# The later half's norm and K ahead of the first half's splitting, and half of the placings on GpSimd's queue

### What is the reference?

```python
x = x + causal_attention(ln(x))            # stage "a"
x = x + ternary_ffn(ln(x))
x = x + relative_position_attention(ln(x)) # stage POS, 16 heads of 8, keys 512
...
# POS, for each head h of 16:
Q, K, V = (ln(x) @ W.T + b for W, b in (...))
scores = (Q @ K.T + einsum('bhid,ijd->bhij', Q, rel_emb)) / sqrt(8)
out = softmax(scores) @ V
x = x + out @ Wo.T + bo
...
x = x + ternary_ffn(ln(x))
x = x + full_attention(ln(x)[:, :64])      # stage FULL
x = x + routed_adapters(ln(x))
x = x + window_attention(ln(x))            # stage WINDOW
x = x + routed_adapters(ln(x))
```

### Which lines change?

The hand-written list in place of `stagger` lets the later half's norm (VectorE) come before the first half's `mid` and `low` pieces. The later half's projections and its K spreads come before the first half's placings. `q_out` of both halves moves behind the later half's Q placings, beside the first unit. The eight small `relclip` steps on VectorE move from this stretch to slot 15 of stage "a". In all three attention stages the placings of head group 1 are issued by GpSimd's queue, those of head group 0 still by SyncE's.

```diff
-              15: [("tern", 1, 1), ("tern", 1, 2)] + feed[1][1:4]}
+              15: [("tern", 1, 1), ("tern", 1, 2)] + feed[1][1:4] + [("relclip", n) for n in range(RELCLIP)]}
...
-    later = [e for p in parts[1:] for e in ahead[p] if e[0] in ("spread_q", "place_q", "q_out")]
-    ahead = [[e for e in c if e not in later] for c in ahead]
-    ahead[0] = ahead[0][6:]
-    order.some(stagger(1, *ahead))
-    order.some([("qh_make", 0, 0), ("qh_make", 0, 1)] + [("relclip", n) for n in range(RELCLIP)]
-               + [("qh_make", 1, 0), ("qh_make", 1, 1)])
+    order.some([("turnx", 0)] + [e for e in ahead[1] if e[0] in ("norm_a", "norm_b", "rstd", "newton", "normalise")])
+    spreads = {(what, p): [(f"spread_{what}", POS, p, part) for part in range(3)] for what in "kq" for p in parts}
+    order.some([("proj_k", POS, 0), spreads["k", 0][0], ("proj_q", POS, 0), spreads["q", 0][0], ("turnx", 1), ("mid", POS, 0), spreads["k", 0][1],
+                spreads["q", 0][1], ("proj_k", POS, 1), ("low", POS, 0), spreads["k", 0][2], spreads["q", 0][2], ("proj_q", POS, 1),
+                spreads["k", 1][0], ("mid", POS, 1), spreads["k", 1][1], ("low", POS, 1), spreads["k", 1][2], ("proj_v", POS, 0),
+                ("place_k", POS, 0, 0), ("place_q", POS, 0, 0), ("qh_make", 0, 0), ("qh_make", 0, 1), ("proj_v", POS, 1), ("place_k", POS, 1, 0),
+                ("place_k", POS, 0, 1), ("place_q", POS, 0, 1), ("place_k", POS, 1, 1), ("qh_make", 1, 0), ("qh_make", 1, 1)])
+    later = [*spreads["q", 1], ("place_q", POS, 1, 0), ("place_q", POS, 1, 1), ("q_out", 0), ("q_out", 1)]
...
         def place(engine, what, a, p, hg):
-            if p == 0 and hg == 0:
+            if p == 0:
                 engine.wait_ge(prep_pool, 1 if a == POS else 2)
-            if hg == 0:
-                engine.wait_ge(spread[what, p], 16 * 3 * (a + 1))
+            engine.wait_ge(spread[what, p], 16 * 3 * (a + 1))
...
+        def placing(engine, group):
+            def place_k(ev, a, p, hg):
+                if hg == group:
+                    place(engine, "k", a, p, hg)
+            def place_q(ev, a, p, hg):
+                if hg == group:
+                    place(engine, "q", a, p, hg)
+            return {"place_k": place_k, "place_q": place_q}
...
-            walk({"load": load, "spread_k": spread_k, "spread_q": spread_q, "place_k": place_k, "place_q": place_q, "q_out":
-                  q_out, "qh_load": qh_load, "store": store})
+            walk({"load": load, "spread_k": spread_k, "spread_q": spread_q, "q_out": q_out, "qh_load": qh_load, "store": store,
+                  **placing(sp, 0)})
...
-            walk({"prep": prep, "qh_mask": qh_mask})
+            walk({"prep": prep, "qh_mask": qh_mask, **placing(pool, 1)})
```

More of the change, by code:

```diff
@@ L687, in spread_q @@
                 spread_out(sp, ev, "q", a, p, part)
[L689 to L693, removed]
             def q_out(ev, p):
```

### Where does the old version spend its time?

How to read it: one execution, slowest core, us unless ns; L and a number is a source line. 1 busy time by engine, 2 the same in 40 slices (tenths; PEclk the granted TensorE clock), 3 DMA queues, 4 the chain that set the end, 5 groups by cost and what they waited for, 6 DMA issues and landing times.

```text
span 390.0 us, 9403 instructions; the slowest of 8 cores (382.3 to 390.0 us)
## 1 busy us (share of the span) xinstructions
PE 316.8 (81%) x3894; PEld 262.3 (67%) x3894; DVE 235.9 (60%) x624; ACT 152.7 (39%) x358; POOL 33.5 (9%) x33
## 2 busy tenths in 40 slices
PE   8598663999999999976837989897877649996875
PEld 6476553899999988854735767775666536774754
DVE  5676454465445554753346888896447638985536
ACT  1325220144333434442112666666561304555560
POOL 9100000078304000000000000000000000000000
PEclk9899868799999999996586999999998688999998
DMA  6800046504013000002012000000000264000000
GB/s 163 295 1 2 20 116 153 146 21 110 3 40 71 2 2 2 3 14 68 2 22 59 3 3 2 2 3 0 3 2 0 82 158 89 3 2 2 2 0 29
DMA packets 12777, 16.53 MB, mean 42 GB/s; under 512 B 1408, under 2 KB 10496, under 8 KB 12224
## 3 DMA queue, kind: packets, MB, share of 16 engines
q1 hardware_dynamic: 12736, 15.93, 16.1%
HBM read 11.54 MB, written 4.39 MB: 41 GB/s over the span
## 4 chain that ended last, share of the span: by engine, by line
PE 62%; ACT 14%; DVE 11%; DMA 6%; issue 4%; SPq 2%; ACTq 0%; DVEq 0%
PE SB L894 10%; PE MB L1007 9%; PE SB L927 8%; PE SB L865 6%; ACT PT L1130 5%; PE SB L877 4%; ACT sq L1207 4%; DMA slots_k<-K 3%; PE TB L917 2%; PE SB L948 2%; DVE MX L1293 2%; PE SB L869 2%; DVE nt L1346 2%; PE SB L1056 1%; PE MB L785 1%
## 5 line engine op out<-in xcount | busy, mean ns | idle before, releaser
L1130 ACT ACTIVATE PT<-SB 128x512 f32<-128x512 f32 x156 | 84.8, 594 | 103.4 <-PE SB L927 103.3
L1293 DVE TENSOR_REDUCE MX<-SB 128x128 bf16<-128x512 f32 (+3 forms) x122 | 100.3, 825 | 24.1 <-PE SB L865 11.1
L1301 DVE TENSOR_REDUCE NM<-TB 128x2 bf16<-128x256 bf16 (+2 forms) x83 | 38.8, 468 | 37.5 <-PE TB L917 37.2
L927 PE MATMUL SB<-negident_b,NM 128*128 128x256 bf16 (+1 forms) x372 | 49.8, 262 | 3.6 <-DVE NM L1301 3.5
L865 PE MATMUL SB<-QO,KO 128*128 128x128 bf16 x368 | 35.5, 232 | 16.4 <-DMA KO<-slots_k 6.3
L894 PE MATMUL SB<-QH,W 128*128 128x128 f32 x320 | 48.7, 290 | 0.0
L865 PEld LDWEIGHTS SB<-QO,KO 128*128 128x128 bf16 x368 | 23.8, 103 | 29.2 <-issue 16.1
L894 PEld LDWEIGHTS SB<-QH,W 128*128 128x128 f32 x320 | 41.3, 196 | 0.0
L1007 PE MATMUL MB<-PT,VO 128*16 128x128 f32 x1120 | 38.4, 278 | 2.2 <-issue 0.8
L927 PEld LDWEIGHTS SB<-negident_b,NM 128*128 128x128 bf16 x372 | 31.5, 100 | 9.8 <-DVE NM L1301 5.6
L877 PE MATMUL SB<-QP,KP 128*128 128x64 bf16 x512 | 28.9, 196 | 5.9 <-DMA KP<-slots_k 5.9
(11 more groups left out here) (210 smaller groups left out, 420.4 us busy)
## 6 DMA issues: line engine op xcount, KB each, us to landing
QH<-q_scratch SPq DMA_DIRECT2D x3, 1024.0 KB, 8.2
W<-packed_dram SPq DMA_DIRECT2D x1, 1874.0 KB, 10.2
PT<-packed_dram SPq DMA_DIRECT2D x1, 968.5 KB, 7.5
W<-packed_dram SPq DMA_DIRECT2D x1, 932.0 KB, 4.7
slots_k<-K SPq DMA_DIRECT2D x4, 192.0 KB, 3.2
slots_q<-Q SPq DMA_DIRECT2D x4, 192.0 KB, 2.8
KP<-slots_k SPq DMA_DIRECT2D x8, 96.0 KB
QP<-slots_q SPq DMA_DIRECT2D x8, 96.0 KB
```

The source lines that it names most:

```text
L927: ins = pe.matmul(dst, NM[:, r, i:i + 1].broadcast_to([P, P]), negident_b[:, :].unsqueeze(1).broadcast_to([P, reps, P]), start=False, stop ...
L1130: act.activation(probs(a, 2 * it + hg)[:, t, h0:h0 + nh, i0:i0 + ni], slots(a, r)[:, t, :, :], ACT.Exp, scale=8.0 ** -0.5).then_inc(draine ...
L1293: ins = dve.tensor_reduce(dst, src, AX.X, ALU.max)
L1301: dve.tensor_reduce(NM[:, r, 0:q], TB[:, 0:P * q].rearrange("p (q j) -> p q j", q=q), AX.X, ALU.max).then_inc(rowmax_ready, 1)
```

### What were the times without the change?

| | before |
|---|---|
| time, median of 3 runs | 393.52 us |
| the profiled execution | 391.8 us |
| its span, slowest core (core 5) | 390.0 us |
| TensorE matmul busy | 316.8 us, 81% |
| VectorE busy | 235.9 us, 60% |
| ScalarE busy | 152.7 us, 39% |
| GpSimd busy | 33.5 us, 9% |
| matmul in the chain that ended last | 62% |
| transfers in that chain | 6% |
| ... of these slots_k<-K | 3% |

### Did it help?

Run time stayed within half a per cent, down by 0.43%.

The changed kernel takes 390.12 us (median of 20 runs, 387.29 to 393.08), the kernel before, run beside it, 392.12 us. The ratio is 0.9957, with a 95% interval of 0.9939 to 0.9976. The kernel before took 407.6 and 407.5 us in two of its 20 runs, in a slower state of the chip, and the ratios in this document compare fast runs alone, so they are not the quotients of the medians. By the ratio the change saves 1.7 us (0.0043 of 392.12), a quarter of the 6.6 us that were forecast, and it lies inside 2%. The median lies just inside the forecast range of 382.0 to 390.5.

The account below looks back on a forecast made before the run. The prediction took the later half's K on its way to the first score matmul as the bound. An earlier start (6.4), minus clip work (0.3), plus clock (0.5) gave 6.6 us off about 392.5: 386.0 us, range 382.0 to 390.5.

Parts of the forecast that it names:

- What bounds the start: First score matmul: bound by the way of the later half's K to it, not an engine; TensorE waits 5.93 us.
- How far the K moves up: Later half's last K piece: under way at 59.14 before, issued near 54 after the change.
- the 2.4 to 3 us of the forecast: Later half's last K piece: time to land after its issue near 54, ahead of its placing.
- The price of the placing: Later half's K placing ahead of the first score: 2.63 us as before, plus 0.5 us of issue.
- the 0.4 us of an issue: Later stages, placings split over two queues: nothing that ends a wait gets shorter by more than this.
- its slower rival: Strongest way to slower, about 396 us: includes GpSimd's slower issuing costing the other stages 2 us each.
- The 0.5 us of clock: TensorE ahead of scoring: the shorter gap may return 0.5 us of low clock.
- the 0.3 us for the clip steps: Clip work moved to an earlier stage: 1.86 us of VectorE, mostly absorbed by a 1.6 us wait; 0.3 us cost.
- TensorE's query copies: TensorE ahead of scoring: its 4.96 us of query copies end near 58, so they do not set the start.
- its 60.4 us: First score matmul: scoring starts near 60.4, so 6.4 us sooner.
- The way to the slower side: Second tile: query store issued later, load and masks do not move up, scoring still near 86; about 396 us overall.

### Why was the prediction wrong in its size?

Direction right, size wrong. The forecast was 6.6 us off the kernel before, to 386.0 us. Measured were 1.7 us: 390.12 us beside 392.12 us, ratio 0.9957 (0.9939 to 0.9976).

**What bounds the start: right.** The first score matmul of the POS stage waits for the later half's K, not for an engine. Before, TensorE was idle for 5.04 us ahead of it (mean of the eight cores), after for 7.27 us.

**How far the K moves up: right.** On the core whose trace was read, the last K piece of the later half was under way at 59.14 us, and the forecast had it issued near 54 us. Over the eight cores the end of its issue went from 59.09 to 54.07 us, 5.0 us sooner. Its landing then costs less of the path than the 2.4 to 3 us of the forecast: the K placing goes out 1.96 us after the last spread's issue, as soon as SyncE has issued two other placings (four transfers), and 5.8 us sooner than before.

**The price of the placing: this step failed.** The last step ahead of the first score is the later half's K placing of head group 0, the wanted placing. The forecast carried over the 2.63 us that it had taken in the old trace, plus issue. It took 6.79 us on the profiled core. As a mean from its issue to the first score it went from 3.13 to 6.78 us, which gives back 3.65 of the 5.8 us and leaves 2.1 us. The old price held for a placing that had no other placing just ahead of it or beside it on another queue. The forecast had the first score 6.4 us sooner; it came 2.1 us sooner. In the new order the first half's placings are issued just ahead of it, where before they went out ahead of the later half's spreads, and GpSimd's queue sends 576 KB of head group 1, which the first four units do not need, in parallel with it.

**The main cause is the group 1 placings that run beside it.** With only GpSimd's placings of head group 1 held back until the wanted placing had landed, the wait from its issue to the first score fell from 6.78 to 4.73 us, the first score came at 61.15 in place of 62.81 us, and the kernel took 387.76 us beside 392.5 us (ratio 0.9869, interval 0.982 to 0.9918, that of the changed kernel 0.9939 to 0.9976). Holding back the later half's Q spreads too brought only 0.2 us more. What remained, 4.53 against 3.13 us of before, may come from the first half's group 0 placings, which are now just ahead on the same queue. No run took these away, and with both held back the transfer engines were busy for only 0.57 of the wait (0.72 before), so full engines do not explain it: this part stays open.

**The second queue was taken for free, and was not.** The forecast counted the split over two queues as at most the 0.4 us of an issue, and its slower rival blamed GpSimd's issuing. With the new order and all placings on SyncE's queue the kernel took 388.58 us beside 392.5 us (0.9891), better than with two queues (0.9957). With the old order and two queues nothing changed (0.9982, interval 0.9952 to 1.0013). With group 1 on ScalarE's queue in place of GpSimd's, the first score was no sooner (63.72 us) and the ratio much the same (0.9938), so it is not GpSimd's issuing that costs, but that head group 1 goes out beside the wanted placing. On one queue, head group 1 stood behind the wanted placing and the wait was 4.92 us. The Trainium skill says in "DMA: Bandwidth & Descriptors", section "Issuing engines are not separate DMA queues", that whichever engine starts them, the transfers run on the same 16 engines, and a second issuer saves only the time of issuing. The runs agree: with two queues in the old order the last K spread was issued 1.0 us sooner (58.07 in place of 59.09 us), and the first score stayed where it was (64.83, before 64.94 us). The same page of the Trainium skill, section "Queues, rings and completion order", says that an engine takes turns between the queues that have work for it. By that rule, transfers on a second queue do not stand behind the first queue's but take a share beside them, and the 6.78 us with two queues against 4.92 us with one agree.

**Small terms.** The 0.5 us of clock did not come: the gap on TensorE grew instead of shrinking. On core 0 of the changed kernel it is 8.70 us long, the granted clock is 0.50 (1.2 GHz) from 60 to 66 us, and the first unit's eight relative-position matmuls take 2.06 us, against 1.14 us at full clock. Before the change these matmuls took 2.05 to 2.06 us on six of the eight cores, 1.59 us on one and 1.14 us on one. After it they took 2.05 to 2.06 us on all eight. The 0.3 us for the clip steps cannot be seen: the later half's residual row starts at 43.66 us after and 43.72 us before (means). TensorE's query copies ended at 55.5 us, not 58, and set nothing. The forecast's own steps from the issue near 54 us add up to 59.5 to 60.1 us, not to its 60.4 us; this does not change the account. FULL waits for its keys as before (6.4 us, before 6.3).

**The way to the slower side did not come about.** It had the second tile's scoring held near 86 us by the load and the masks of its queries. The store of the queries is issued later in the order, but the load behind it left at 68.68 in place of 71.63 us, and the masks began at 77.18 in place of 80.33, both 3 us sooner as the start itself was; the profiled cores differ. There was room besides: before, the masks were done at 84.61 us and the second tile's scoring began only at 89.06 us, after at 81.45 and 85.72 us, and on no core did TensorE wait for them.

**What stays open.** By the two ratios, holding head group 1 back saved 3.5 us on the changed kernel, more than the 1.7 us by which the first score moved. The intervals are half a per cent to each side, and the time is that of the slowest core. Over all cores and executions the mean span fell from 385.2 to 383.6 us, 1.6 us, which is what the start gave. For the change itself the mean span fell by 2.9 us and the first score came 2.1 us sooner; whether a later wait for placed Q (4.4 us before, 3.7 after, with overlapping cores) gave the rest was not separated. Open, too, are the 1.4 us that remain with everything else held back, and whether the placing's rate is set by the core's own engines or by the DRAM that the cores share.

### What carries over to other kernels?

A transfer's time read from a trace is its price in the company that it had there. Before carrying it into a new order, list what will be under way when it goes out, on every queue: what is just ahead of it on its own queue, and what is beside it on another. The busy share of the transfer engines does not replace this list: at a share of 0.92 the wait was 6.78 us with the second queue beside it and 4.73 us without. When several transfers are ready together, the queue is a tool of priority: put what the next unit waits for first, and keep what is needed later behind it on the same queue or behind a wait, rather than beside it on another queue.

### What was not expected of the hardware?

The same placing of a K half's group 0 (two transfers of 96 KB) was in use 3.13 us after its issue with no other placing just ahead or beside it, 4.53 us just behind two other placings of its queue, and 6.78 us with a second queue beside it as well. What was issued behind it on its own queue cost little: 0.2 us for three spreads of Q (4.73 against 4.53 us), although they raised the busy share of the transfer engines from 0.57 to 0.92. A second queue for the same work made the start 1.05 us later (62.81 against 61.76 us), although it took six issues out of SyncE's queue and the last K spread was issued 0.85 us sooner.

A gap on the path cost more than its own length. On core 0 before, TensorE was idle for 2.69 us ahead of the first score, the granted clock was 1.00 (2.4 GHz) from 60 to 70 us, and the eight relative-position matmuls of the first unit ran in 1.14 us. On core 5 before, it was idle for 5.93 us, the granted clock was 0.50 (1.2 GHz) from 66 to 72 us, and they took 2.05 us. From its first score matmul to that of the next unit, the first unit took 1.66 us on core 0 and 3.10 us on core 5, and the second 1.78 and 2.83 us.
